# Second pass of a spectral block: x handed in twice (plain and turned), modes stored by row tile, loads tied to older stores

## The chip, the cores and the metric

One Trainium2 chip, one core of it. A core has TensorE (PE; its weight loads are listed apart as PEld), VectorE (DVE), ScalarE (ACT), GpSimd (POOL) and SyncE (SP), which run their own instruction streams and meet at semaphores, and 16 DMA engines, fed here by the queues of SP and ACT. The metric is device microseconds of the whole launch; lower is better.

## The reference, cut to what matters

`x` is 8 x 256 x 256 x 64 (batch, row, column, channel), float32, 134 MB. Two layers follow one another.

```
def gn(v): group norm over (row, column, 2 channels), no affine
x = x + silu(spectral0(gn(x)) + gn(x) @ W_res + b_res)   # 16 + 16 row modes x 16 column modes, mixed 64 -> 64
x = x + spectral1(gn(x))                                 # 16 + 16 row modes x 17 column modes, mixed 64 -> 64
spectral(v) = irfft2(mix(rfft2(v) cut to the low modes))
```

The transforms are matmuls with cosine and sine tables.

## The kernel before

The launch is five stages, one after the other.

1. `forward0` reads x once: forward transform of layer 0 and the sums of squares for its norm.
2. `mix_modes` ("m0"): 16 rounds, one per column mode, mix channels and write the mixed modes to DRAM (`y0`).
3. `pixels0`, the second pass: reads x again, makes layer 0's output for every pixel, stores it to DRAM (`x1`), and at the same time makes the forward transform of layer 1 from it.
4. `mix_modes` ("m1"): 17 rounds, writes `y1`.
5. `pixels1`: reads `x1`, adds layer 1's inverse transform, writes `out`.

A batch is 16 chunks (`PER`) of 16 image columns, 1 MB each: 128 partitions x 2 (`J`) x 1024 floats. A tile on chip holds rows on partitions and (column, channel) along the free axis.

**pixels0.** It runs batch by batch in two halves of 8 chunks; a half has 32 steps (`STEPS`), 4 per chunk: a chunk is two blocks (`a`) by two row halves (`j`), a step is 512 output columns. In each step PE

- turns the x of the next step (`turn`, L827): four 128x128 transposes against the identity into PSUM `pt`; DVE copies the result to SBUF `xt` (L1009), since the channel product needs channels on partitions;
- makes the inverse transform's last factor (`G.last`, L689) into `z`, and adds x times the scaled `W_res` with `xt` as stationary operand (L863).

ACT takes silu of `z` (L920), POOL adds it to x in place (L934), and SP stores the chunk to `x1` (L770). Six steps behind, PE makes the forward transform of the new chunk (`forward`, L837), ACT copies it out (`t_copy`, L904) and SP stores it to a scratch `t1` in two stores of 33 rows x 2 KB (L775); half a batch of it is loaded back turned (`u_load`, L782). In steps 20 and 28 PE makes layer 1's modes of the batch before, in two bursts (`burst`, L147). ACT squares the new chunk (L897); DVE sums one row half over columns (L973), POOL adds up the other (`collect`, L946).

The order in time is written out by hand: tables say in which step each piece comes (`sums_at`, `BURST_AT`, `AFTER`), and SP's program is one line of waits and issues. `Inverse.load` (L628) brings the mixed modes of the next batch, 16 loads per batch (4 row tiles of 32 partitions, 4 pieces each), issued in chunk 7 of a first half, and first needed in step 3 of the second half (`G.tensor`, L649). Each row tile gets all 64 channels and uses 16 of them. x has four chunk slots (`SLOTS`); a slot's next load is issued three chunks ahead, after the store of the chunk just finished has landed (L801).

**pixels1** keeps a whole batch of x1 chunks in SBUF (16 slots). `InverseWhole.load` (L1062) brings a batch's modes for two row tiles, each by a load of 32 rows and one of 2 rows (8448 B a row, all 64 channels, 32 of them used). They are issued two steps before PE needs them (L1086).

**The mix stages.** In each round ACT and SP issue four stores each of 16 KB (L482, L418; 16 partitions x 1 KB, whose DRAM side is 2 parts x 8 batches) and SP one of 4 KB; in m1 SP then issues the weights of the round four ahead (L586, 1 MB).

Of the kernel before, what the change touches and what calls it, by code (L numbers as in the profile page):

```python
# [40 lines left out]
class Layer:  # L41


    def __init__(self, ky, groups):
        self.KY = ky
        self.KYR = RI * ky
        self.NG = groups
        self.GP = P // groups
        self.RR = C // (groups * GC)
        self.S = KN * self.KYR  # L50
        self.R = ky
# [342 lines left out]
def mix_modes(nc, lay, tag, k, sq, spectrum, y_dram, wt, early=None):  # L394
# [5 lines left out]
    with Tiles(nc, tag) as t:  # L400
        xr = t.sb("xr", [P, 2, S, 4, B])
        ys = t.sb("ys", [P, YS, 2, 4 * C])
# [10 lines left out]
        STORES = 4 * 2 + 1  # L413
        with nc.Block() as block:
            @block.sync
            def _(sp):
# [4 lines left out]
                for r in range(R):  # L421
                    y = r % YS
                    sp.wait_ge(edged, 2 * (r + 1))
                    if r == 0 and lay is L0:
                        sp.wait_ge(biased, 2)
                    for g in range(4):
                        store(y_dram[:, :, r, 4 * g:4 * g + 4], ys[32 * g + B:32 * g + ROW, y, 0], y)
                    store(y_dram[:, :, r, 2 * S:], yh[B:ROW, y, 0:C], y)
# [7 lines left out]
            def _(pe):  # L436
# [12 lines left out]
                for r in range(R):  # L449
# [6 lines left out]
                    for m in range(4):  # L456
                        for part in range(2):
                            for g in range(4):
                                for half in range(2):
                                    rows = slice(half * C, (half + 1) * C)  # L460
                                    mm = nc.tensor.matmul(py[32 * g:32 * g + ROW, z, half, m * C:(m + 1) * C],
# [5 lines left out]
            def _(act):  # L467
                act.wait_ge(step, 6)
                nc.scalar.activation(st[:, SD], st[:, VAR], ACT.Sqrt).then_inc(root, 1)
                for r in range(R):  # L470
# [7 lines left out]
                    nc.scalar.activation(ys[0:ROW, y, 0, 0:C], py[0:ROW, z, 0, 0:C], ACT.Copy).then_inc(edged, 1)  # L478
                    nc.scalar.activation(ys[0:ROW, y, 1, 0:C], yh[0:ROW, y, 0:C], ACT.Copy, scale=-1.0).then_inc(edged, 1)
                    act.wait_ge(edged, 2 * (r + 1))  # L480
                    for g in range(4):
                        act.dma_start(y_dram[:, :, r, S + 4 * g:S + 4 * g + 4], ys[32 * g:32 * g + RI * B, y, 1]).then_inc(stored[y], 16)  # L482

            @block.vector
            def _(dve):
# [35 lines left out]
                for r in range(R):  # L521
# [9 lines left out]
                    if r == 0 and lay is L0:  # L531
                        dve.wait_ge(edged, 2)
                        dve.wait_ge(biased, 1)
                        nc.vector.scalar_tensor_tensor(out=ys[0:2 * B, 0, 0, 0:C], in0=bt[:], scalar=float(PIX),
                                                       in1=ys[0:2 * B, 0, 0, 0:C], op0=ALU.mult, op1=ALU.add).then_inc(biased, 1)
# [68 lines left out]
class Inverse:  # L604
# [14 lines left out]
    def load(self, sp, b):  # L619
# [16 lines left out]
    def channel(self, r, g):  # L636
        return g * (C // self.lay.NG) + GC * r

    def tensor(self, pe, r, b, half):
# [6 lines left out]
        for cc in range(GC):  # L646
            for g in range(lay.NG):
                rows = slice(lay.GP * g, lay.GP * g + lay.KYR)
                mm = self.nc.tensor.matmul(self.bank(r, g)[0:KG, cc * P:(cc + 1) * P], self.y[rows, :, self.channel(r, g) + cc],  # L649
# [61 lines left out]
def pixels0(nc, lay, k, x_dram, y_dram, x1_dram, t_dram, u_dram, spectrum, sq):  # L711
# [3 lines left out]
    SUB = 4  # L715
    with Tiles(nc, "b") as t:
        x = t.sb("x", [P, SLOTS, J, WC * C])
        sl = t.sb("sl", [P, SB, BANK])
        xt = t.sb("xt", [P, 2, BANK])
        q = t.sb("q", [P, BLK, J, BANK])  # L720
        part = t.sb("part", [P, 2 * SUB, C])
        red = t.sb("red", [P, WB + PER // SUB, C])
        ts = t.sb("ts", [P, 2, BANK])
        u = t.sb("u", [P, HALF, ROWS, C])
        pt = t.ps("pt", [P, BANK])
# [4 lines left out]
        names = ("turned", "turned_copied", "pixels", "silu", "added", "summed", "t_copied", "squared", "reduced", "pooled",  # L730
                 "folded", "final", "u_loaded", "modes", "kept", "tick")
        (turned, turned_copied, pixels, silu, added, summed, t_copied, squared, reduced, pooled,
         folded, final, u_loaded, modes, kept, tick) = (t.sem(n) for n in names)
        tab = k["cols_w1"][:].rearrange("p (a t m) -> p a t m", a=HALF, t=3)
        total = red[:, 0:WB].rearrange("p w c -> p (w c)")
        XIS = [range(0, KN // 2), range(KN // 2, KN)]
# [7 lines left out]
        BURST_AT = {20: 0, 28: 1}  # L744
        KEEP_AT = {21: 0, 29: 1}
        AFTER = {"forward": 6, "square0": 4, "square1": 6, "t_copy": 7, "reduce0": 7, "reduce1": 11, "fold": 11, "total": 12}
# [15 lines left out]
        with nc.Block() as block:  # L762
            @block.sync
            def _(sp):
                def load(b, n):
                    sp.dma_start(x[:, n % SLOTS], x_dram[b, n]).then_inc(loaded[n % SLOTS], 16)

                def x1_store(b, n):
# [15 lines left out]
                def body(b, half, after, new):  # L784
                    first, last = is_first(b), after is None
                    for s in range(UNIT):
                        n = UNIT * half + s
                        before = (b, n - 1) if n else (b - 1, PER - 1)
                        if s == UNIT - 1 and new is not None:
                            G.load(sp, new)  # L790
                        if not (first and n == 0):
                            x1_store(*before)
                            t_store(*before)
                        if s == 1 and not (first and half == 0):
                            u_load(b if half else b - 1, 1 - half)
                        if first and n == 0:
                            load(0, SLOTS - 1)
                        elif not (last and s + SLOTS - 1 >= UNIT):
                            sp.wait_ge(summed, PER * b + n)
                            sp.wait_ge(squared, 2 * (PER * b + n))  # L800
                            sp.wait_ge(x1_stored[(n - 1) % SLOTS], 4 * 16 * b + 16 * ((n - 1) // SLOTS) + 16)  # L801
                            ahead = n + SLOTS - 1
                            load(*((b, ahead) if ahead < PER else (b + 1, ahead - PER)))

                G.load(sp, 0)
                for n in range(SLOTS - 1):
                    load(0, n)
# [8 lines left out]
            def _(pe):  # L816
                G.first_tensor(pe)

                def turn(b, half, i):
                    n, (a, j) = UNIT * half + i // SB, divmod(i % SB, J)  # L820
                    if i % SB == 0:
                        pe.wait_ge(loaded[n % SLOTS], 16 * (PER // SLOTS) * b + 16 * (n // SLOTS) + 16)
                    step = SB * PER * b + STEPS * half + i
                    if not is_first(step):
                        pe.wait_ge(turned_copied, step)
                    for c in range(4):
                        tr = nc.tensor.transpose(pt[:, c * P:(c + 1) * P], x[:, n % SLOTS, j, a * BANK + c * P:a * BANK + (c + 1) * P], k["ident"][:])  # L827
                    tr.then_inc(turned, 1)
# [12 lines left out]
                def burst(v, n):  # L841
                    if n == 0:
                        pe.wait_ge(u_loaded, 32 * (v + 1))
                    else:
                        pe.wait_ge(kept, 2 * v + 1)
                    modes_of(nc, tp, u, tab, L1, XIS[n], True, True).then_inc(modes, 1)

                def body(b, half, after, new):
                    first, last = is_first(b) and half == 0, after is None
                    G.complete(pe, b, half)  # L850
                    for i in range(STEPS):
                        s, (a, j) = i // SB, divmod(i % SB, J)
                        step = SB * PER * b + STEPS * half + i
                        if i + 1 < STEPS:
                            turn(b, half, i + 1)
                        elif not last:
                            turn(b if half == 0 else b + 1, 1 - half, 0)
# [3 lines left out]
                        pe.wait_ge(turned_copied, step + 1)  # L861
                        for c in range(4):
                            mm = nc.tensor.matmul(z[:, i % 2, c * P:(c + 1) * P], xt[:, i % 2, c * P:(c + 1) * P], k["wscaled"][:, b],  # L863
# [404 lines left out]
```

## Time and profile before

| | |
|---|---|
| time, median of 3 runs | 2781.27 us (2780.61 to 2788.87) |
| the profiled execution | 2770.47 us, of it 2768.7 us from first to last instruction (span) |
| busy share of the span | PE 86%, PEld 59%, DVE 57%, POOL 44%, ACT 42% |
| data moved | 779.83 MB, 282 GB/s over the span |
| mean granted TensorE clock | 0.821 of full speed |

Busy shares are means over five stages with different limits, so the stages are read one by one. The DMA share is the mean busy share of the 16 DMA engines; one that is full all the time shows 1.0, and one that waits for another is not seen in the mean.

### The profile page before, as it was taken

To read this page: it belongs to the slowest core of one execution; us is meant where nothing else is said; L and a number is where in the kernel's file an instruction comes from. 1 tells how busy PE (TensorE), PEld (TensorE's weight loads), DVE (VectorE), ACT (ScalarE), POOL (GpSimd) and SP (SyncE) were. 2 spreads that over 40 slices of the span, in tenths; PEclk is the share of its full clock that TensorE was granted. 3 is DMA by queue.
4 is the path that set the end of the run, shared out by engine and by line. 5 is a ranking of instruction groups with operands and counts; after the bars stand their busy time and mean duration, and the time that the engine had idled before them with its cause. 6 is when DMAs were issued, how large, how long until landed. Compare 5 with 4: busy or idle time off the path is not lost. (4 is left out here: it accounts for less than half of the span.)

```text
span 2768.7 us, 61447 instructions
## 1 busy us (share of the span) xinstructions
PE 2381.0 (86%) x24678; PEld 1642.8 (59%) x24678; DVE 1570.9 (57%) x1725; ACT 1159.5 (42%) x1697; POOL 1212.2 (44%) x644
## 2 busy tenths in 40 slices
PE   6999996388989989989899899999547988899999
PEld 2665565266777767767777677777434444444443
DVE  5988883265656656556566565665323444444445
ACT  5887771155545545455455454555111111111110
POOL 5876770056756657666576566768100000000000
PEclk9999996589999999999999999999755555555555
DMA  9998892448777777777776877777559999999998
GB/s 393 346 366 306 323 372 116 125 141 238 246 218 241 237 226 235 227 231 247 213 257 214 241 241 224 245 239 233 197 178 389 393 396 393 399 417 410 400 402 349
DMA packets 137910, 779.83 MB, mean 282 GB/s; under 512 B 18784, under 2 KB 40962, under 8 KB 50434
## 3 DMA queue, kind: packets, MB, share of 16 engines
q1 hardware_dynamic: 135258, 773.86, 79.6%
q8 instruction: 188, 3.08, 0.4%
q10 hardware_dynamic: 2376, 2.16, 0.2%
q14 instruction: 88, 0.72, 0.1%
HBM read 485.76 MB, written 290.20 MB: 280 GB/s over the span
## 5 line engine op out<-in xcount | busy, mean ns | idle before, releaser
L934 POOL TENSOR_TENSOR b_x<-b_x,b_sl 128x1024 f32<-128x1024 f32 x256 | 606.1, 2368 | 585.3 <-ACT b_sl L920 585.0
L1009 DVE COPY b_xt<-b_pt 128x512 f32<-128x512 f32 x512 | 353.9, 691 | 382.0 <-PE b_pt L827 335.2
L863 PEld LDWEIGHTS b_z<-k_wscaled,b_xt 128*128 128x128 f32 x4096 | 545.5, 194 | 21.9
L920 ACT ACTIVATE b_sl<-b_z 128x512 f32<-128x512 f32 x512 | 305.4, 597 | 577.3 <-PE b_z L863 563.0
L863 PE MATMUL b_z<-k_wscaled,b_xt 128*128 (+1 forms) x4096 | 545.9, 276 | 0.0
L1189 DVE TENSOR_TENSOR x_x<-x_x,p_z 128x1024 f32<-128x1024 f32 x256 | 312.8, 1222 | 372.0 <-PE p_z L1113 372.0
L1113 PE MATMUL p_z<-p_g,k_inv_h 33*128 33x512 f32 x1024 | 460.8, 1078 | 1.2 <-ACT p_g L1094 1.2
L827 PE MATMUL b_pt<-k_ident,b_x 128*128 128x128 f32 x2048 | 328.8, 284 | 124.0 <-DVE b_xt L1009 121.6
L827 PEld LDWEIGHTS b_pt<-k_ident,b_x 128*128 128x128 f32 x2048 | 230.1, 143 | 242.2 <-DVE b_xt L1009 148.5
L1094 ACT ACTIVATE p_g<-p_pg 128x512 f32<-128x512 f32 x128 | 76.0, 597 | 586.7 <-PE p_pg L1086 503.8
L946 POOL TENSOR_TENSOR b_red<-b_red,b_q 128x512 f32<-128x512 f32 x248 | 316.9, 1278 | 0.3
L332 POOL TENSOR_TENSOR a_red<-a_red,a_q 128x1024 f32<-128x1024 f32 x120 | 288.7, 2406 | 46.2 <-ACT a_q L294 37.4
L897 ACT ACTIVATE b_q<-b_x 128x1024 f32<-128x1024 f32 x256 | 269.7, 1054 | 81.9 <-POOL b_x L934 38.5
L242 PE MATMUL a_tp<-w_arena,k_rows_h 128*64 128x512 f32 x1024 | 261.0, 615 | 25.2 <-DMA w_arena<-in_x 25.2
L354 DVE TENSOR_REDUCE a_red<-a_q 128x64 f32<-128x1024 f32 x128 | 261.8, 2051 | 30.6 <-ACT a_q L294 29.3
L1113 PEld LDWEIGHTS p_z<-p_g,k_inv_h 33*128 33x128 f32 x1024 | 141.4, 313 | 231.7 <-DVE x_x L1189 157.8
L294 ACT ACTIVATE a_q<-w_arena 128x2048 f32<-128x2048 f32 x128 | 247.5, 1934 | 69.4 <-DVE a_red L354 48.0
L666 DVE SCALAR_TENSOR_TENSOR b_g<-b_g,k_signs,b_pg 34x512 fp32r<-34x512 f32 x256 | 191.2, 751 | 136.5 <-ACT b_g L661 130.6
L973 DVE TENSOR_REDUCE b_part<-b_q 128x64 f32<-128x512 f32 x256 | 262.7, 1057 | 8.4 <-ACT b_q L897 5.0
L1086 PEld LDWEIGHTS p_pg<-k_inv_w,p_y 34*64 34x64 f32 x4096 | 156.0, 247 | 164.5 <-issue 164.4
L837 PE MATMUL b_tp<-b_x,k_rows_h 128*64 128x512 f32 x1024 | 250.2, 609 | 3.1 <-POOL b_x L934 3.1
L689 PE MATMUL b_z<-b_g,k_inv_h 98*128 98x512 f32 x512 | 246.8, 482 | 0.0
(77 smaller groups left out, 1835.6 us busy)
## 6 DMA issues: line engine op xcount, KB each, us to landing
w_arena<-in_x SPq DMA_DIRECT2D x128, 1024.0 KB, 6.0
b_x<-in_x SPq DMA_DIRECT2D x128, 1024.0 KB, 6.7
x<-b_x SPq DMA_DIRECT2D x128, 1024.0 KB, 8.8
x_x<-x SPq DMA_DIRECT2D x128, 1024.0 KB, 10.0
out<-x_x SPq DMA_DIRECT2D x128, 1024.0 KB, 7.7
m_w<-in_w SPq DMA_DIRECT2D x17, 1024.0 KB, 10.5
b_y<-y SPq DMA_DIRECT2D x64, 264.0 KB, 9.4
t<-b_ts SPq DMA_DIRECT2D x256, 66.0 KB
```

What stands on the lines that cost most here:

```text
L332: nc.gpsimd.tensor_tensor(total, total, q[:, s % 2, 1], ALU.add).then_inc(pooled, 1)
L354: nc.vector.tensor_reduce(red[:, s], q[:, s % 2, 0].rearrange("p (w c) -> p c w", c=C), AX.X, ALU.add).then_inc(reduced, 1)
L827: tr = nc.tensor.transpose(pt[:, c * P:(c + 1) * P], x[:, n % SLOTS, j, a * BANK + c * P:a * BANK + (c + 1) * P], k["ident"][:])
L863: mm = nc.tensor.matmul(z[:, i % 2, c * P:(c + 1) * P], xt[:, i % 2, c * P:(c + 1) * P], k["wscaled"][:, b], start=False, stop=True, skip_ ...
L897: nc.scalar.activation(q[:, a], x[:, s % SLOTS, :, cols(a)], ACT.Square).then_inc(squared, 1)
L920: nc.scalar.activation(sl[:, i % SB], z[:, i % 2], ACT.Silu).then_inc(silu, 1)
L934: nc.gpsimd.tensor_tensor(here, here, sl[:, J * a:J * (a + 1)], ALU.add).then_inc(added, 1)
L946: nc.gpsimd.tensor_tensor(total, total, q[:, a, 1], ALU.add).then_inc(pooled, 1)
L973: nc.vector.tensor_reduce(part[:, 2 * (s % SUB) + a], q[:, a, 0].rearrange("p (w c) -> p c w", c=C), AX.X, ALU.add).then_inc(reduced, 1)
L1009: nc.vector.tensor_copy(xt[:, i % 2], pt[:]).then_inc(turned_copied, 1)
L1113: mm = self.nc.tensor.matmul(z[:, a], self.k["inv_h1"][rows, j * P:(j + 1) * P], self.g[rows, half, WB * n:WB * (n + 1)], start=True, stop ...
L1189: nc.vector.tensor_tensor(here, here, z[:, j].rearrange("p a n -> p (a n)"), ALU.add).then_inc(added, 1)
```

## The change

- x is handed in a second time, turned on the host (`in_xt`): the transposes on PE and the copies on DVE go, and pixels0 loads each chunk's turned form in two loads of 512 KB (128 partitions x 4 KB) into 8 block slots; a slot is loaded again when its pixels are done (`xt_next`).
- The x load of chunk n + 1 is issued at the top of SP's chunk n, behind the landing of the store of chunk n - 3 (`LAG`); the plain x is now first needed by POOL's add, which waits for it. `u_load` moves from chunk 1 to chunk 2 of a half.
- The mixed modes are stored as [part, batch, mode, row tile, row, channels of the tile]: a row tile loads its own channels alone, a quarter of the bytes in layer 0 and half in layer 1. The stores of the mix stages become 16 x 4 x 256 B (layer 0) or 16 x 2 x 512 B (layer 1); the loads of pixels0 have (2 parts, 16 modes) as their outer counts in DRAM; those of pixels1 are four of 17 rows (4224 B a row).
- The first loads of modes are split between SP's and ACT's queues.
- Modes of layer 1 have a PSUM bank of their own (`sx`, in place of `pt`) and are made in eight pieces in steps 16 to 19 and 24 to 27.
- DVE sums both row halves (1024 in place of 512 elements an instruction); POOL's `collect` goes.

```diff
 class Inverse
-        self.y = t.sb("y", [P, KG, C])
+        self.y = t.sb("y", [P, KG, lay.CG])
-    def load(self, sp, b):
+    def load(self, sp, b, tiles):
-        src = self.y_dram[b].rearrange("i y r c -> (i y) r c")
-        for g in range(lay.NG):
+        for g in tiles:
+            src = self.y_dram[:, b, :, g]
...
-                sp.dma_start(y[:, dst:dst + rows.stop - rows.start], src[:, rows]).then_inc(self.loaded, 16)
+                sp.dma_start(y[:, dst:dst + rows.stop - rows.start], src[:, :, rows]).then_inc(self.loaded, 16)
 def pixels0
+    TSLOTS, LAG = 8, 3
-        xt = t.sb("xt", [P, 2, BANK])
+        xt = t.sb("xt", [P, TSLOTS, J, BANK])
+                def xt_next(b, n, a):
+                    v, m = divmod(BLK * (PER * b + n) + a + TSLOTS, BLK * PER)
+                    if v < B:
+                        sp.wait_ge(pixels, J * (BLK * (PER * b + n) + a + 1))
+                        xt_load(v, m // BLK, m % BLK)
                     for s in range(UNIT):
+                        v, ahead = divmod(PER * b + n + SLOTS - LAG, PER)
+                        if v < B and not (first and n < LAG):
+                            used = PER * b + n - LAG
+                            sp.wait_ge(summed, used + 1)
+                            sp.wait_ge(squared, 2 * (used + 1))
+                            sp.wait_ge(x1_stored[used % SLOTS], 16 * (used // SLOTS) + 16)
+                            load(v, ahead)
+                        if s == 2 and not (first and half == 0):
+                            u_load(b if half else b - 1, 1 - half)
                         if s == UNIT - 1 and new is not None:
-                            G.load(sp, new)
+                            G.load(sp, new, range(lay.NG))
                             x1_store(*before)
+                        xt_next(b, n, 0)
                             t_store(*before)
-                        if s == 1 and not (first and half == 0):
-                            u_load(b if half else b - 1, 1 - half)
...
+                        xt_next(b, n, 1)
...
-                    for c in range(4):
-                        tr = nc.tensor.transpose(pt[:, c * P:(c + 1) * P], x[:, n % SLOTS, j, a * BANK + c * P:a * BANK + (c + 1) * P], k["ident"][:])
...
-                        nc.vector.tensor_copy(xt[:, i % 2], pt[:]).then_inc(turned_copied, 1)
 class InverseWhole
-            for part in (slice(0, 32), slice(32, lay.KYR)):
-                sp.dma_start(self.y[lay.GP * g + part.start:lay.GP * g + part.stop, 0:ROWS], src[part]).then_inc(self.loaded, 16)
+            for i in range(RI):
+                first = lay.GP * g + lay.KY * i
+                sp.dma_start(self.y[first:first + lay.KY, 0:ROWS], self.y_dram[i, b, :, g]).then_inc(self.loaded, 16)
 def build
-    y1 = scratch("y1", [B, RI, L1.KY, ROWS, C])
+    y1 = scratch("y1", [RI, B, L1.KY, L1.NG, ROWS, L1.CG])
```

## Rows read from the trace of the kernel before

**Rows 1.** Windows, by stage: window, us, busy by engine (count), clock, DMA share, GB/s.
```profile
0.00:430.00 430.00, 388.95 (x3452) 237.68 (x3453) 334.05 (x219) 314.12 (x313) 297.26 (x132) 0.96 0.90 350
...
540.00:1957.00 1417.00, 1267.91 (x11492) 1015.95 (x11492) 853.21 (x1078) 741.88 (x1153) 914.93 (x512) 0.97 0.76 230
1957.00:2080.00 123.00, 54.82 (x2446) 48.47 (x2446) 37.28 (x85) 14.13 (x53) 0.00 (x0) 0.58 0.50 175
2080.00:2769.00 689.00, 620.10 (x5120) 297.43 (x5120) 312.75 (x256) 76.02 (x128) 0.00 (x0) 0.50 0.98 397
```

**Rows 2.** Timeline of SP in pixels0, two batches' mode loads: start, us, what.
```profile
810.43 8.72 SPq L628 DMA_DIRECT2D b_y<-y  x16
...
988.20 8.45 SPq L628 DMA_DIRECT2D b_y<-y  x16
```

**Rows 3.** Timeline of PE in pixels0, two steps: start, us, what.
```profile
814.31 0.48 PE L689 MATMUL b_z<-b_g,k_inv_h 98*128 98x512 f32 x1
...
815.87 0.48 PE L689 MATMUL b_z<-b_g,k_inv_h 98*128 98x512 f32 x1
...
817.17 1.94 PE L837 MATMUL b_tp<-b_x,k_rows_h 128*64 128x512 f32 x8
```

**Rows 4.** The page, costliest groups: busy us, mean ns of one | idle before.
```profile
L1009 DVE COPY b_xt<-b_pt 128x512 f32<-128x512 f32 x512 | 353.9, 691 | 382.0 <-PE b_pt L827 335.2
...
L827 PE MATMUL b_pt<-k_ident,b_x 128*128 128x128 f32 x2048 | 328.8, 284 | 124.0 <-DVE b_xt L1009 121.6
...
L354 DVE TENSOR_REDUCE a_red<-a_q 128x64 f32<-128x1024 f32 x128 | 261.8, 2051 | 30.6 <-ACT a_q L294 29.3
```

**Rows 5.** DMA view of pixels0, 700 to 1800 us: issues, KB each, us to landing.
```profile
DMA packets 55232, 257.51 MB, mean 234 GB/s; under 512 B 7896, under 2 KB 20568, under 8 KB 27936
...
b_x<-in_x SPq DMA_DIRECT2D x100, 1024.0 KB, 6.7
x<-b_x SPq DMA_DIRECT2D x100, 1024.0 KB, 8.8
t<-b_ts SPq DMA_DIRECT2D x200, 66.0 KB
b_y<-y SPq DMA_DIRECT2D x48, 264.0 KB, 10.0
...
b_y<-y SPq DMA_DIRECT2D x24, 8.0 KB, 10.9
b_u<-t SPq DMA_DIRECT2D x12, 0.2 KB, 6.5
```

**Rows 6.** DMA view of the whole span: ACT's queue (packets, MB, share) and its issues.
```profile
q10 hardware_dynamic: 2376, 2.16, 0.2%
...
y<-m_ys ACTq DMA_DIRECT2D x132, 16.0 KB
```

**Rows 7.** Timeline of SP in m1, the stores of three rounds.
```profile
1991.83 2.45 SPq L418 DMA_DIRECT2D y<-m_ys  x4
...
2015.08 2.66 SPq L418 DMA_DIRECT2D y<-m_ys  x4
...
2057.73 4.81 SPq L418 DMA_DIRECT2D y<-m_ys  x4
```

**Rows 8.** Timeline of SP in pixels1, two batches' mode loads.
```profile
2225.24 1.59 SPq L1062 DMA_DIRECT2D p_y<-y  x4
...
2310.49 1.62 SPq L1062 DMA_DIRECT2D p_y<-y  x4
```

**Rows 9.** Line 1062: who waited for it, us and times.
```profile
  PE p_pg L1086: 73.7, 8
```

**Rows 10.** Timeline of PE at the start of pixels0, its first work.
```profile
540.18 2.04 PE L649 MATMUL b_pg<-k_inv_w,b_y 32*98 32x128 f32 x32 [28.67 <-DMA b_y<-y]
```

**Rows 11.** Windows inside pixels0, columns as in Rows 1.
```profile
823.90:827.30 3.40, 0.37 (x2) 0.38 (x3) 0.69 (x1) 0.00 (x0) 1.19 (x1) 0.50 0.98 193
...
840.90:844.30 3.40, 2.20 (x18) 1.92 (x17) 1.81 (x3) 2.69 (x5) 1.73 (x2) 1.00 0.79 327
```

More of the change, by code:

```diff
@@ L413, in mix_modes, with mode, groups, to @@
         STORES = 4 * 2 + 1
+        def mode(row, m):
+            return row.rearrange("p (g m c) -> p m g c", g=NG, m=4)[:, m]
+        def groups(row):
+            return row.rearrange("p (g n) -> p g n", g=NG)
+        def to(r, first, n):
+            return y_dram[:, r, :, first:first + n].rearrange("q g m c -> q g (m c)")
         with nc.Block() as block:
@@ L784, in body @@
                 def body(b, half, after, new):
-                    first, last = is_first(b), after is None
+                    first = is_first(b)
                     for s in range(UNIT):
@@ L788, in body @@
                         before = (b, n - 1) if n else (b - 1, PER - 1)
+                        v, ahead = divmod(PER * b + n + SLOTS - LAG, PER)
[7 more added lines that the diff above has]
+                            u_load(b if half else b - 1, 1 - half)
                         if s == UNIT - 1 and new is not None:
-                            G.load(sp, new)
+                            G.load(sp, new, range(lay.NG))
                         if not (first and n == 0):
                             x1_store(*before)
+                        xt_next(b, n, 0)
+                        if not (first and n == 0):
                             t_store(*before)
-                        if s == 1 and not (first and half == 0):
-                            u_load(b if half else b - 1, 1 - half)
[L796 to L807, printed above, removed]
+                        xt_next(b, n, 1)
+                G.load(sp, 0, range(0, lay.NG, 2))
+                for m in range(TSLOTS):
+                    xt_load(0, m // BLK, m % BLK)
+                    if m % BLK:
+                        load(0, m // BLK)
                 units_in_line(sp, body)
@@ L839, in forward, with mode @@
                     mm.then_inc(summed, 1)
-                def burst(v, n):
-                    if n == 0:
+                def mode(v, n, i):
+                    if i == 0:
                         pe.wait_ge(u_loaded, 32 * (v + 1))
-                    else:
-                        pe.wait_ge(kept, 2 * v + 1)
-                    modes_of(nc, tp, u, tab, L1, XIS[n], True, True).then_inc(modes, 1)
+                        if not (is_first(v) and n == 0):
+                            pe.wait_ge(kept, 2 * v + n)
+                    xis = range(KN // 2 * n + 2 * i, KN // 2 * n + 2 * i + 2)
+                    mm = modes_of(nc, sx[:, 2 * i * L1.KYR:], u, tab, L1, xis, i == 0, i == 3)
+                    if i == 3:
+                        mm.then_inc(modes, 1)
                 def body(b, half, after, new):
@@ L853, in body @@
                         step = SB * PER * b + STEPS * half + i
[L854 to L857, printed above, removed]
+                        if j == 0:
+                            m = BLK * (UNIT * half + s) + a
+                            pe.wait_ge(xt_loaded[m % TSLOTS], 16 * (BLK * PER // TSLOTS) * b + 16 * (m // TSLOTS) + 16)
                         if not (isinstance(step, int) and step < 2):
@@ L866, in body @@
                         for _, c in due(["forward"], i, first):
[L867 to L870 removed]
                             forward(b, half, c)
[L872 to L874 removed]
+                        if i in MODES_AT and half == 0 and not first:
+                            mode(b - 1, *MODES_AT[i])
                         if i in sums_at and not last:
                             G.tensor(pe, sums_at[i], after, 1 - half)
[L878 removed]
                 units(pe, body)
@@ L882, in _ @@
                         forward(B - 1, 1, c)
-                pe.wait_ge(t_copied, NCH)
-                burst(B - 1, 0)
-                burst(B - 1, 1)
+                for n, i in MODES_AT.values():
+                    mode(B - 1, n, i)
             @block.scalar
             def _(act):
+                G.load(act, 0, range(1, lay.NG, 2))
                 G.first_scalar(act)
@@ L1004, in body @@
                     for i in range(STEPS):
-                        step = SB * PER * b + STEPS * half + i
-                        dve.wait_ge(turned, step + 1)
-                        if not (isinstance(step, int) and step < 2):
-                            dve.wait_ge(pixels, step - 1)
-                        nc.vector.tensor_copy(xt[:, i % 2], pt[:]).then_inc(turned_copied, 1)
                         if i in low_at and not last:
```

121 lines of the change are left out of this document (44 added, 77 removed).

## The prediction, made before the changed kernel was run

> **What bounds the kernel now.** I read the stage windows first [rows 1]: pixels0 takes 1417 us of the 2768.7, pixels1 689, m1 123. In pixels0 the reader should see that no engine is full: PE is busy 1267.9 of 1417 us (89%), the DMA engines 76%. The costliest groups say what PE's gaps are [rows 4]: of 124.0 us in which PE sat idle before a transpose, 121.6 ended with DVE's copy of the turned x. So transposes, copies and their handshake set pixels0's pace, with the DMA engines three quarters full beside them. A batch's period is read from the loads of modes that open it: 988.20 - 810.43 = 177.8 us [rows 2].
>
> pixels1 is the other way round: DMA share 0.98 at 397 GB/s, which is 405 GB/s at a full share, 25.3 GB/s an engine, 2.59 us for 1 MB [rows 1]. Yet PE waits there for one transfer, the loads of modes: 73.7 us in 8 waits, 9.2 each [rows 9]. They are issued two steps ahead, behind stores and loads in the same rings, in a period of 2310.49 - 2225.24 = 85.3 us [rows 8]. In m1 the rounds come every (2015.08 - 1991.83)/5 = 4.65 us at first and (2057.73 - 2015.08)/8 = 5.33 later [rows 7].
>
> **How many DMA engines a transfer gets** decides more here than the transposes, and the packet counts tell it. ACT's queue has 132 stores of 16 rows each and 2376 packets [rows 6]: 132 x 16 = 2112 are data, 264 are left, 2 a store: one small closing packet per engine that takes part, so two engines carry a store whose outer counts are (2, 8) in DRAM and 16 on chip. In pixels0 the window has 7896 packets under 512 B [rows 5]. 24 loads of modes of 32 rows x 256 B make 768; 100 x loads, 100 x1 stores, 96 loads of modes (those of 248 KB, not shown, are 24 too) and 12 of u, at 16 closing packets each, make 4928; 2200 are left, 11 for each of the 200 `t` stores, whose outer count is 33. All three fit one rule: the largest number up to 16 that divides the outermost count of both sides (2 and 16: 2; 33: 11; 32 or 128: 16). By it the new loads of pixels0, (2, 16) in DRAM on 32 partitions, run on 2 engines, and those of pixels1, 17 rows, on 1. The Trainium skill states this rule ("DMA: Bandwidth & Descriptors", section "Why a DMA increments its semaphore by 16 and not by 1"), and the trace agrees wherever it can be counted (2 and 11); no row here shows a count of 17. If 17 rows spread over all engines, pixels1 would lose nothing, the rival "spread" below.
>
> **The change, part by part.**
>
> *Transposes and copies gone.* Without a transpose a step is 817.17 - 815.87 = 1.30 us of PE, with one 815.87 - 814.31 = 1.56 [rows 3]: 0.26 x 64 = 16.6 us a batch come off 1267.9/8 = 158.5, so 142 us of PE stay; taking the whole 328.8/8 = 41 us of the group off [rows 4] gives 117. PE alone would allow 117 to 142 us a batch, if nothing else bound it. The 15 us a batch of waits for DVE go too.
>
> *Turned x loaded.* This adds 16.8 MB a batch, 16 x 2.59 = 41.4 us of all engines. What the batch then asks of engines 0 and 1 (I take it that transfers on 2 use the same two):
> - x, x1 and turned x: 48 x 2.59 = 124.3 us;
> - `t`: 32 stores of 66 KB, 2.16 MB on 11 engines at 25.3 GB/s: 7.8 us;
> - `u`: 2.16 MB in pieces of 256 B: between 5.3 (bytes at 405 GB/s) and 13 (two landings of 6.5 [rows 5]); I take 7, nearer to the bytes, since a landing holds latency too;
> - modes: a quarter of (8 x 264 + 4 x 248 + 4 x 8) KB is 0.80 MB on two engines: 15.9 us, no less than the 7.9 us that 3.2 MB now take on sixteen.
>
> The sum is 155 us. How full do rings stay? forward0, also with four slots, has a share of 0.90, pixels1 with 16 slots 0.98 [rows 1]; I take 0.94, between, because turned x has four chunks of lead. 155/0.94 = 165 us a batch, against 177.8: **-12.8 x 8 = -102 us**. Bounds: 155/0.98 = 158, -157 us; and, if every transfer keeps the engine time that it has now in a queue that starts and stops, 0.76 x 177.8 + 41.4 - 7.9 + 15.9 = 184.5, +54 us. Nearer to the first, since starts vanish in a queue that does not run dry. With 142 of PE under 165 of DMA, PE is no longer the bound.
>
> *Modes' wait inside pixels0.* The 16 loads are issued over 8.5 us [rows 2], occupy two engines 16 us behind whatever is queued, and are needed 7 steps later, 7 x 165/64 = 18 us. PE will stop some 10 us a batch. It costs nothing while the DMA engines are the bound, since turned x and stores pile up behind meanwhile; 142 + 10 stays under 165. If the cover is gone, it costs 8 x 10 = 80 us. [...]
>
> *DVE and POOL.* A reduce of 1024 elements takes 2051 ns [rows 4]; 32 a batch are 66 us, about 33 more than the halves now, less 64 x 0.69 = 44 of copies. DVE (853/8 = 107), ACT (93) and POOL (114, less `collect`) [rows 1] all lie under 165: nothing.
>
> *SP's new order.* The x load of chunk n+1 waits for the store of chunk n-3; behind this wait stand the store of chunk n-1, two turned loads and `t`. The store was issued some 1.5 chunks earlier, 15 us, and lands in 8.8 [rows 5]: nothing. If it lands after 15 us, everything behind it on SP slips; that is the rival "unfed". Two more issues a chunk, 0.5 us each at the loads' rate [rows 2], are nothing to SP. `u` one chunk later is still long before step 16: nothing.
>
> *pixels1's modes.* 4 x 17 x 4224 B = 287 KB on one engine are 11.4 us; now the first engines have at most 6 rows of 8448 B, 2.0 us. The wait of 9.2 [rows 9] becomes 18.6 by this, +9.4; by the work of engine 0, 32 x 2.59 + 11.4 = 94.3 against a period of 85.3, +9.0; if part of the queue ahead drains during the longer wait, perhaps +5. I take **+8 x 8 = +64 us** (bounds: +40 to +75; spread over 16 engines, half the bytes, -1 x 8).
>
> *m1's stores.* Two engines now carry all stores, beside every load of weights; on 16 the later rounds should keep the early pace: 8 x (5.33 - 4.65) = 5.4, **-6 us** (0 to -10). In m0 nothing else is queued: nothing. Issue cost of a store with a third count: nothing, bound +0.2 us x 4 x 33 = +26, an estimate from the spread of four issues, 2.45 to 4.81 us [rows 7].
>
> *Start of pixels0.* PE now waits 28.67 us for the first modes [rows 10]. Two engines need 15.9 us where sixteen needed 7.9; SP's and ACT's queues feed the same two engines, so the split saves issue time alone: **+5 us** (0 to +10).
>
> *Modes in eight pieces*: the same matmuls: nothing (0 to -3 a batch, hidden by DMA).
>
> Sum: -102 + 64 - 6 + 5 = -39 us. The span goes from 2768.7 to 2730, the profiled execution from 2770.5 to 2731; the median of the runs lies 11 us above that execution, so 2781 - 39 = **2742**.
>
> **Rivals.**
> - *Unfed rings* (slower). The DMA share in pixels0 stays at forward0's 0.90 or less, because x still has four slots and every transfer waits for engines 0 and 1. The price: at 0.90 a batch takes 172 us, -45, total 2781 - 45 + 63 = 2799; at 0.85, 182 us, +36, total 2880. It decides from 170 us a batch (a share of 0.91), where the gain no longer pays for pixels1. For it: a 1 MB load lands in 6.7 us although it needs 2.59 [rows 5]. Against it: pixels1's 0.98.
> - *Spread*: the rule fails for 17 rows and for (2, 16). Then engines 0 and 1 have 155 - 15.9 + 2.0 = 141 us; 150 at 0.94, -222, with pixels1 -8, m1 -6 and start -3: 2542. Against it: the counts of 2 and 11.
> - *Half clock*: stops for modes and DMA keep the clock at half through pixels0; 142 us of PE become up to 284 a batch, +850 us. Against it: the 1.00 at 2.20 of 3.40 [rows 11].
>
> **How the numbers follow.** The forecast (158 to 169 us a batch, 2685 to 2775) 0.46; around its edge with unfed, within 8 us of no change, 0.09; unfed 0.33; spread 0.10; half clock 0.02. About 0.3% is what a measurement can tell from no change. Faster: 0.46 + 0.10 = 0.56; same 0.09; slower 0.33 + 0.02 = 0.35. Unfed at 0.87 gives 178 us a batch, about 2845. The range 2650 to 2845 leaves out spread (0.10), half clock and the worst of unfed (0.08).
>
> **What would show it.** pixels0: period of its modes' loads near 165 us, DMA share above 0.85, no transposes, PE waiting for DMA, one stop a batch before L649. pixels1: period near 93 us, the wait for modes near 17 us each, DMA share below 0.98. m1: rounds at 4.65 us to the end. Packet counts: 17 data packets and one closing packet per mode load in pixels1. Wrong if pixels1 keeps 85 us, or if pixels0's period is above 170.

## The result, and the profile after

The changed kernel takes 2661.05 us (median; 2658.24 to 2666.95) against 2780.94 for the kernel before on the same chip: ratio 0.9567 [0.9541, 0.9594]. The forecast was 2742; the sign held, but the gain is 120 us where 39 were forecast. The profiled execution has a span of 2656.4 us, 112.3 less than before. By the points at which SP issues the first loads or weights of each stage, it lies here:

| stretch | before | after | difference | forecast |
|---|---|---|---|---|
| to pixels0's first load of modes (forward0, m0) | 522.6 | 509.2 | -13.4 | 0 |
| pixels0, to m1's first weights | 1452.8 | 1297.4 | -155.4 | -102 + 5 |
| m1, to pixels1's first load of modes | 104.2 | 89.1 | -15.1 | -6 |
| pixels1, to the end | 689.1 | 760.7 | +71.6 | +64 |

The stage windows of the changed kernel (columns as in [rows 1]):

```profile
0.00:430.00 430.00, 389.00 (x3428) 237.15 (x3428) 334.10 (x219) 314.08 (x313) 296.92 (x132) 0.96 0.91 349
430.00:509.20 79.20, 43.20 (x2199) 36.07 (x2195) 33.69 (x88) 13.40 (x50) 0.00 (x0) 0.56 0.23 65
509.20:1804.00 1294.80, 1098.59 (x9654) 846.38 (x9654) 730.14 (x567) 712.87 (x1153) 603.62 (x256) 0.91 0.89 344
1804.00:1895.00 91.00, 40.31 (x2242) 35.52 (x2240) 34.30 (x83) 14.12 (x53) 0.00 (x0) 0.54 0.67 225
1895.00:2657.00 762.00, 598.87 (x5120) 276.16 (x5120) 313.33 (x257) 76.01 (x128) 0.00 (x0) 0.50 0.87 356
```

pixels0 has turned from PE (89%) to DMA: 0.76 became 0.89, PE fell to 85%, and the clock is 0.91, so nothing halved it. pixels1 went the other way, from a share of 0.98 to 0.87.

**pixels0.** The window from its third load of modes to the last, five batches in full swing, for the kernel before and then the one after; length over five is the period:

```profile
810.43:1698.70 888.27, 797.14 (x7347) 640.01 (x7344) 534.58 (x675) 462.07 (x721) 571.87 (x321) 0.98 0.78 233
```

```profile
774.14:1553.48 779.34, 688.53 (x6058) 530.28 (x6057) 456.29 (x356) 443.54 (x721) 377.14 (x160) 0.93 0.92 357
```

177.7 us a batch became 155.9, at a DMA share of 0.92 and a clock of 0.93. Next PE's steps in the timeline [rows 3], the first work at the start [rows 10], and from the page the group of POOL's adds and that of the inverse transform's first factor:

```profile
807.84 0.49 PE L703 MATMUL b_z<-b_g,k_inv_h 98*128 98x512 f32 x1
...
808.99 0.48 PE L703 MATMUL b_z<-b_g,k_inv_h 98*128 98x512 f32 x1
...
810.12 0.47 PE L703 MATMUL b_z<-b_g,k_inv_h 98*128 98x512 f32 x1
```

```profile
534.45 2.04 PE L663 MATMUL b_pg<-k_inv_w,b_y 32*98 32x128 f32 x32 [32.63 <-DMA b_y<-y]
```

```profile
L948 POOL TENSOR_TENSOR b_x<-b_x,b_sl 128x1024 f32<-128x1024 f32 x256 | 603.6, 2368 | 764.5 <-DMA b_x<-in_x 400.2
...
L663 PE MATMUL b_pg<-k_inv_w,b_y 32*98 32x128 f32 x2048 | 108.6, 354 | 108.8 <-DMA b_y<-y 98.2
```

A step is 1.13 to 1.15 us (1.30 was forecast). POOL now idles 400 us for x. PE waits 98.2 us for modes, 32.6 of them at the start and (98.2 - 32.63)/7 = 9.4 a batch after it. In the DMA view [rows 5] landings have become longer:

```profile
x<-b_x SPq DMA_DIRECT2D x71, 1024.0 KB, 13.5
b_xt<-in_xt SPq DMA_DIRECT2D x140, 512.0 KB, 11.5
b_x<-in_x SPq DMA_DIRECT2D x70, 1024.0 KB, 12.2
```

**The mix stages.** The store lines of ACT (times in ns: minimum, median, maximum of an issue), first of the kernel before, with SP's own stores, then after, then SP's stores of three rounds of m1 [rows 7], the first, the tenth and the last of 17:

```profile
L482 ACTq DMA_DIRECT2D y<-m_ys x132: 579/710/1196, 446.8 to 2072.0; - x132
...
L418 SPq DMA_DIRECT2D y<-m_ys x132: 567/575/2389, 447.1 to 2071.6; - x132
```

```profile
L496 ACTq DMA_DIRECT2D y<-m_ys x132: 310/445/1885, 447.5 to 1891.0; - x132
```

```profile
1817.98 2.43 SPq L432 DMA_DIRECT2D y<-m_ys  x4
...
1855.98 2.66 SPq L432 DMA_DIRECT2D y<-m_ys  x4
...
1889.64 1.78 SPq L432 DMA_DIRECT2D y<-m_ys  x4
```

An issue takes ACT 445 ns in place of 710. In m0 a round is 3.85 us (SP's stores run from 447.78 to 505.50 in 15 rounds) where it was 4.68, and ACT's timeline shows why, first before, then after: the copy that opens the next round starts 0.10 to 0.11 us behind the fourth store and waits for nothing ("issue"), so ACT goes round without a pause but for 0.82 us of DVE's, and its four issues are part of the round.

```profile
498.57 3.12 ACTq L482 DMA_DIRECT2D y<-m_ys  x4
501.80 0.38 ACT L475 ACTIVATE m_yh<-m_py 128x256 f32<-128x256 f32 x1 [3.25 <-issue]
```

```profile
501.79 2.02 ACTq L496 DMA_DIRECT2D y<-m_ys  x4
503.91 0.38 ACT L489 ACTIVATE m_yh<-m_py 128x256 f32<-128x256 f32 x1 [2.16 <-issue]
```

In m1 a round is (1855.98 - 1817.98)/9 = 4.22 us at first and (1889.64 - 1855.98)/7 = 4.81 later, 4.48 on average; before it was (2069.78 - 1986.75)/16 = 5.19. There ACT's next copy waits for PE, so the issues alone do not make the round (see e5).

**pixels1.** SP's loads of modes [rows 8] and who waited for them [rows 9]:

```profile
2062.39 2.07 SPq L1050 DMA_DIRECT2D p_y<-y  x4
...
2155.78 2.52 SPq L1050 DMA_DIRECT2D p_y<-y  x4
```

```profile
  PE p_pg L1074: 161.9, 8
```

The period is 93.4 us where it was 85.3, the wait 20 us a batch where it was 9.2.

### The profile page after: what moved, and what is told of

Its sections match the earlier page's. It is cut to its first block and busy times, and to the rows that moved or that the text cites. A ratio compares the mean times of both kernels' runs of the same rounds, so it can differ in the third digit from the quotient of the medians.

```text
span 2656.4 us, 55515 instructions
## 1 busy us (share of the span) xinstructions
PE 2170.0 (82%) x22630; PEld 1431.3 (54%) x22630; DVE 1445.6 (54%) x1213; ACT 1130.5 (43%) x1697; POOL 900.5 (34%) x388
## 3 DMA queue, kind: packets, MB, share of 16 engines
q1 hardware_dynamic: 177312, 886.13, 85.3%
## 5 line engine op out<-in xcount | busy, mean ns | idle before, releaser
L881 PEld LDWEIGHTS b_z<-k_wscaled,b_xt 128*128 128x128 f32 x4096 | 562.4, 199 | 23.5
L967 DVE TENSOR_REDUCE b_part<-b_q 128x64 f32<-128x1024 f32 x256 | 499.8, 1960 | 117.7 <-ACT b_q L908 113.2
L881 PE MATMUL b_z<-k_wscaled,b_xt 128*128 (+1 forms) x4096 | 562.3, 282 | 0.0
L703 PE MATMUL b_z<-b_g,k_inv_h 98*128 98x512 f32 x512 | 259.1, 506 | 67.7 <-ACT b_sl L931 46.6
L1074 PE MATMUL p_pg<-k_inv_w,p_y 34*64 34x64 f32 x4096 | 145.9, 329 | 162.8 <-DMA p_y<-y 161.9
L295 ACT ACTIVATE a_q<-w_arena 128x2048 f32<-128x2048 f32 x128 | 247.4, 1933 | 70.2 <-DVE a_red L355 48.3
L1074 PEld LDWEIGHTS p_pg<-k_inv_w,p_y 34*64 34x64 f32 x4096 | 134.7, 217 | 253.6 <-issue 253.6
L854 PE MATMUL b_tp<-b_x,k_rows_h 128*64 128x512 f32 x1024 | 258.2, 626 | 6.6 <-POOL b_x L948 6.5
L663 PE MATMUL b_pg<-k_inv_w,b_y 32*98 32x128 f32 x2048 | 108.6, 354 | 108.8 <-DMA b_y<-y 98.2
L703 PEld LDWEIGHTS b_z<-b_g,k_inv_h 98*128 98x128 f32 x512 | 100.5, 196 | 167.9 <-issue 80.9
L675 ACT ACTIVATE b_g<-b_pg 64x512 fp32r<-64x512 f32 x256 | 148.4, 585 | 41.7 <-PE b_pg L663 41.7
## 6 DMA issues: line engine op xcount, KB each, us to landing
b_x<-in_x SPq DMA_DIRECT2D x128, 1024.0 KB, 12.2
x<-b_x SPq DMA_DIRECT2D x128, 1024.0 KB, 13.4
```

The source lines that it names most:

```text
L703: return self.nc.tensor.matmul(z, self.k["inv_h"][:, j * P:(j + 1) * P], self.g[0:KG, half, w:w + WB], start=True, stop=True, skip_group_c ...
L967: nc.vector.tensor_reduce(part[:, BLK * (s % SUB) + a], q[:, a].rearrange("p j (w c) -> p c (j w)", c=C), AX.X, ALU.add).then_inc(reduced, 1)
L1074: mm = self.nc.tensor.matmul(self.bank(r, g)[RP * a:RP * (a + 1), cc * n:(cc + 1) * n], self.y[rows, :, self.GC * r + cc], self.k["inv_w1" ...
```

## The experiments

Four theories were tried. *One engine*: in pixels1 the 17-row loads sit on one engine. *Pair*: in pixels0 engines 0 and 1, with 155 us of work a batch by the prediction's sum, set the period. Rivals of the pair: the *mean* of the sixteen engines (about 143 us, 0.92 of the period), PE with its handshakes, or the circuit of an x slot. *Issue*: the mix stages are paced by what their stores cost to issue. Ratios are against the kernel before.

**e1: pixels1's 17 rows cut into 16 and 1.**

```diff
-                sp.dma_start(self.y[first:first + lay.KY, 0:ROWS], self.y_dram[i, b, :, g]).then_inc(self.loaded, 16)
+                for part in (slice(0, 16), slice(16, lay.KY)):
+                    sp.dma_start(self.y[first + part.start:first + part.stop, 0:ROWS], self.y_dram[i, b, part, g]).then_inc(self.loaded, 16)
...
```

> The changed kernel with one edit: in pixels1 each load of 17 rows of modes is cut into 16 rows and 1 row. Theory (the 17 rows ride on one DMA engine): 16 rows spread over 16 engines, so 11.4 us of one engine become about 1; PE's waits for modes in pixels1 fall from 161.9 us in 8 to 60 to 80, and the whole from 2661 to 2575 to 2595. Rival (the wait is long because the loads stand in a full queue, or because each row tile's rows are short): waits stay above 140 us and the time within 10 us of 2661.

2573.11 us, ratio 0.9261 [0.9229, 0.9292]. The window of pixels1, and the waiters:

```profile
1894.60:2567.00 672.40, 598.18 (x5120) 275.41 (x5120) 312.64 (x256) 76.03 (x128) 0.00 (x0) 0.50 0.98 403
```

```profile
  PE p_pg L1075: 73.4, 8
```

Twice the issues, and 88 us come back, 2 us more than the expected range has: the share is 0.98 again, the waits are those of before. The packets of SP's queue over the whole run (packets, MB, share), of the changed kernel and then of e1, show the engines:

```profile
q1 hardware_dynamic: 177312, 886.13, 85.3%
```

```profile
q1 hardware_dynamic: 177824, 886.13, 87.9%
```

The 32 loads bring 512 packets more with the same rows, 16 a load: by the prediction's count of closing packets a load of 17 rows had one, on one engine, and its two parts have 16 + 1. One engine was the cause, not the wait's place or the bytes; with half the bytes of modes the stage is now 17 us shorter than before.

**e2: pixels0's loads of modes cut by part**, 16 rows each, so that all engines share them.

```diff
-            src = self.y_dram[:, b, :, g]
-            y = self.y[lay.GP * g:lay.GP * g + lay.KYR]
+            for i in range(RI):
+                src = self.y_dram[i, b, :, g]
+                first = lay.GP * g + lay.KY * i
+                y = self.y[first:first + lay.KY]
...
```

> The changed kernel with one edit: in pixels0 each load of modes is cut by part, 16 rows each, so that it should run on 16 engines in place of 2 (32 loads a batch in place of 16). Theory (engines 0 and 1 set the pace of pixels0): the period falls from 156.5 us to 143 to 148, where PE's 142 us come near, PE's waits for modes in pixels0 (98.2 us in 8, 32.6 of it at the start) mostly go, total 2560 to 2600. Rival A (the chain load of x, add, store sets the pace, whatever engines carry the modes): period 153 to 157, total 2640 to 2665. Rival B (16 more issues hold SP's queue up): slower than 2665.

2620.83 us, ratio 0.9432 [0.9398, 0.9467]. Five batches in full swing, and PE's waits for modes:

```profile
751.76:1521.36 769.60, 690.39 (x6058) 530.37 (x6057) 456.36 (x356) 444.80 (x720) 376.80 (x160) 0.94 0.94 361
```

```profile
  PE b_pg L665: 42.5, 8
```

```profile
q1 hardware_dynamic: 180912, 886.14, 86.9%
```

The packets of SP's queue grow by 3600 for its 120 loads, 30 a load: 2 closing packets became 2 x 16. The pair's work falls from 155 to 141 by this cut (15.9 off, 2.0 on, as in the prediction's rival "spread"), the period only from 155.9 to 153.9. These five batches are 10 of the 40 us; 7 come from the batch before them (159.9 became 153.2), 15 from the start of pixels0 (from its first to its second load of modes 105.1 us become 89.7), 7 from its end. The total lies between the theory's range and that of rival A, and the expected 143 to 148 failed: a second limit lies just under the first.

**e3: both cuts.**

> Both edits of the two other runs together: loads of 16 rows in pixels1 and in pixels0. If both theories hold, the gains add: 2475 to 2535. If only the one on pixels1 holds: 2565 to 2595. If neither: 2650 to 2665.

2541.53 us, ratio 0.9161 [0.9114, 0.9208]. Five batches in full swing, and pixels1:

```profile
751.45:1525.52 774.07, 694.62 (x6059) 533.08 (x6058) 456.46 (x356) 444.65 (x720) 376.75 (x160) 0.93 0.94 360
```

```profile
1863.00:2537.00 674.00, 598.61 (x5120) 275.84 (x5120) 312.92 (x257) 75.98 (x128) 0.00 (x0) 0.50 0.98 402
```

154.8 us a batch in pixels0, 674 in pixels1: the gains add but for 8 of 128 us, which lies within the interval, and the total is 6.5 us above the range for both. It is the fastest version that was run and leaves nothing out, 0.9161/0.9567 = 0.958 of the changed kernel.

**e4: the kernel before, with its modes' DRAM order turned to [part, batch]**, so that a store's 16 rows have one outer count; its loads are cut by part, with all 64 channels.

```diff
-    y0 = scratch("y0", [B, RI, L0.KY, ROWS, C])
+    y0 = scratch("y0", [RI, B, L0.KY, ROWS, C])
...
-                        store(y_dram[:, :, r, 4 * g:4 * g + 4], ys[32 * g + B:32 * g + ROW, y, 0], y)
+                        store(y_dram[:, r, 4 * g:4 * g + 4], ys[32 * g + B:32 * g + ROW, y, 0], y)
...
```

> The kernel before with the two outer counts of the modes' DRAM layout swapped, (part, batch) in place of (batch, part), all else as before: a store of modes has 16 rows of 1 KB as one outer count, on 16 engines in place of 2; the loads are cut by part (16 rows, and 1 row for the 17th) as they no longer merge. Theory (a store whose DRAM side has one outer count is issued faster, 0.45 in place of 0.65 us, and ACT's four issues a round set the pace of the mix stages): rounds of 3.6 to 3.9 us in m0 and m1 in place of 4.6 and 5.2, 25 to 30 us off, total 2745 to 2760. Rival (the shorter rounds of the changed kernel come from the smaller pieces or from the strided order on chip, not from the outer counts): rounds stay at 4.6, total 2770 to 2790.

2847.53 us, ratio 1.0212 [1.0169, 1.0256]: some 2% slower, against the expected total. ACT's stores, and SP's in m0's first and last round:

```profile
L482 ACTq DMA_DIRECT2D y<-m_ys x132: 351/442/1806, 448.6 to 2149.3; - x132
```

```profile
448.87 2.75 SPq L418 DMA_DIRECT2D y<-m_ys  x4
...
504.62 1.69 SPq L418 DMA_DIRECT2D y<-m_ys  x4
```

In m0 what it was built for came out: with the same bytes the issue takes 442 ns and a round (504.62 - 448.87)/15 = 3.72 us, so the order of the modes in DRAM, by itself, brings m0's gain. In m1 it did not: with the same issues a round takes 4.93 us on average, where 3.6 to 3.9 were expected and 5.19 stood before. The loss is in pixels0, 188.4 us a batch, with 32 loads a batch of 16 rows x 8448 B. Five batches in full swing, SP's issuing of one batch's loads, and PE's stop behind it:

```profile
820.63:1762.80 942.17, 811.87 (x7346) 645.76 (x7343) 534.62 (x675) 461.81 (x721) 571.54 (x321) 0.96 0.79 220
```

```profile
1009.35 17.43 SPq L629 DMA_DIRECT2D b_y<-y  x32
```

```profile
1029.80 1.11 PE L828 MATMUL b_pt<-k_ident,b_x 128*128 128x128 f32 x4 [10.07 <-issue]
```

PE's waits for modes, 70.2 us in 3, lie outside these batches, 37.0 of them at the start. Within them SP stands 17.4 us in issuing where 8.5 were enough for 16 loads [rows 2], and behind that PE stops for 8.6 to 10.3 us in each batch, where the kernel before stops for 5.8 to 6.3. That the one makes the other was not tested.

**e5: the modes' layout alone**; pixels0 turns x on PE as before.

> The changed kernel with pixels0's transposes, copies, x loads and order of the kernel before; only the modes' layout, their loads and their stores are the new ones. Theory (the stores' issue time sets m0 and m1, one engine sets pixels1, the transposes set pixels0): the start of pixels0 13 us earlier, m1 15 us shorter, pixels1 72 us longer, and pixels0 at 178 us a batch plus what PE waits for modes on two engines, 0 to 10 us a batch: 2825 to 2905 us. Rival (part of pixels0's gain comes from the modes' loads, half the bytes): pixels0 under 175 us a batch, under 2805 us.

2814.85 us, ratio 1.0114 [1.0088, 1.0139].

```profile
803.28:1674.31 871.03, 795.75 (x7356) 635.14 (x7353) 534.73 (x675) 461.62 (x722) 572.48 (x322) 0.99 0.71 224
```

174.2 us a batch, 3.5 under before, so the rival is right by a little on the period; the total lies between the two ranges. PE's wait for modes in pixels1 is 160.8 us in 8. The layout alone loses 1.1%; on top of it turned x is worth 0.9567/1.0114 = 0.946.

m1 took 100.7 us, 3.5 less than before, where 15 less were expected. Its rounds last 5.28 us on average here, 4.48 in the changed kernel and 4.2 in e1, e3, e6 and e10, all with the same m1 and an issue of 445 to 447 ns. So the new stores set m0's pace, which lies at 3.7 to 3.9 us a round in every run with them, but not m1's, and the changed kernel's -15.1 there is not shown to be theirs. What makes m1 differ stays open.

**e6, e7, e8: what holds e3 at 154.8 us.** Each changes one thing in e3. e6 issues the x load half a chunk earlier (its block of waits stands behind `xt_next(b, n, 0)`):

```diff
-    TSLOTS, LAG = 8, 3
+    TSLOTS, LAG = 8, 2
```

e7 cuts the turned loads to 16 of 128 partitions, e8 leaves out half of the channel products:

```diff
-                    sp.dma_start(xt[:, m % TSLOTS], xt_dram[b, n, :, a]).then_inc(xt_loaded[m % TSLOTS], 16)
+                    some = slice(0, P if is_first(b) and BLK * n + a < TSLOTS else 16)
+                    sp.dma_start(xt[some, m % TSLOTS], xt_dram[b, n, some, a]).then_inc(xt_loaded[m % TSLOTS], 16)
```

```diff
-                        for c in range(4):
+                        for c in range(2):
```

> The kernel with both cuts (2541.5 us, pixels0 at 151 to 153 us a batch), with the x load of chunk n+2 issued in the middle of chunk n, where that of chunk n+1 was issued at its start: half a chunk more of lead, waiting for the store of the chunk two back. Theory A (the circuit of an x slot, load, add, store, load, over four slots sets the pace; GpSimd idles 355 us of 950 for x): pixels0 falls to 143 to 148 us a batch, 2475 to 2515 us. Theory B (DMA engines 0 and 1 or all sixteen are the bound): GpSimd waits less, the period stays within 2 us, 2525 to 2560. Rival C: SyncE now stands behind a store that lands 13.5 us after its issue, with a chunk every 9.6 us, and everything behind it slips: over 2560.

> The kernel with both cuts, in which every load of turned x after the first eight brings 16 of its 128 partitions (the rest of the tile keeps older values, so the pixels are computed from other data): 36 us a batch less for every DMA engine, all instructions the same. Theory (DMA sets pixels0's pace): the period falls to what PE needs with its stops, 142 to 146 us a batch, 2470 to 2505 us, DMA share near 0.75. Rival (PE with its handshakes sets it): period stays at 150 to 153, 2530 to 2555.

> The kernel with both cuts, in which pixels0 multiplies two of the four columns of w of each step (half of the 1x1 products are left out): 64 x 0.5 us = 33 us a batch less of PE, all transfers the same. Theory (DMA sets the pace): period within 3 us of 151 to 153, 2520 to 2560 us, unless the granted clock falls. Rival (PE sets it): period falls towards 130 us or to DMA's 147, 2370 to 2510.

2546.17 us, ratio 0.9155 [0.9137, 0.9174]; 2451.55, 0.8804 [0.8777, 0.8832]; 2508.5, 0.9023 [0.8997, 0.905]. Five batches of each, in this order:

```profile
750.62:1534.42 783.80, 695.77 (x6058) 537.02 (x6057) 456.31 (x356) 444.86 (x720) 376.47 (x160) 0.93 0.93 357
```

```profile
744.75:1458.02 713.27, 671.81 (x6060) 521.42 (x6059) 457.67 (x356) 443.27 (x720) 378.92 (x160) 0.97 0.84 287
```

```profile
740.55:1499.44 758.89, 597.33 (x4781) 401.75 (x4781) 455.26 (x356) 441.72 (x721) 375.52 (x160) 0.89 0.95 368
```

e6 gives 156.8, with a total in theory B's range, but it does not decide on the circuit: in the windows of five batches POOL idles 283 us for x in e3 and 282 in e6, for SP now waits 211 us in 50 waits for the stores that must land before its x loads, where e3 has 22 us in 9. An earlier place in SP's order does not help; whether the four slots hold the pace is not shown. e7 gives 142.7, as expected (its total lies 18 us under the range): 36 us less for every DMA engine bring 12.1, and then PE, 94% busy, is the next limit. (POOL's idle time for x halves too, to 142 us, so a shorter circuit of the slots is part of what e7 changes.) e8 gives 151.8: PE is busy 19.5 us a batch less, not 33, at a clock of 0.89 in place of 0.93, and that brings 3.0; the total falls under the theory's range and just into the rival's by 17 us at the start and end of the stage. So e3 is held mostly by the DMA side, the transfers or the slots that wait for them, at a share of 0.94 to 0.95; what keeps the last 5% stays open.

**e9 and e10: the pair itself.** The changed kernel, with pixels0's loads of modes made once more into a tile that nothing reads; in e9 in their own form, in e10 cut to 16 rows and twice as many. These lines run once for each of eight chunks of a first half, so twice for each row tile `g`:

```diff
...
+                    for dst, n in ((0, ROWS), (ROWS, KG // 2 - ROWS)):
+                        sp.dma_start(more[lay.GP * g:lay.GP * g + lay.KYR, dst:dst + n], y_dram[:, b, :, g, 0:n]).then_inc(again[g], 16)
```

```diff
...
+                    for i in range(RI):
+                        first = lay.GP * g + lay.KY * i
+                        for dst, n in ((0, ROWS), (ROWS, KG // 2 - ROWS)):
+                            sp.dma_start(more[first:first + lay.KY, dst:dst + n], y_dram[i, b, :, g, 0:n]).then_inc(again[g], 16)
```

> The changed kernel, with pixels0's loads of modes made once more a batch, in the same form (two outer rows, 32 partitions), one or two a chunk through the first half, into a tile that nothing reads. By the count of the prediction this is 15.9 us a batch more for engines 0 and 1, and 2 us more on the mean of sixteen. Theory A (one pair of engines carries all these loads and is the bound, 155 us of work in 156.5): the period rises to 170 to 175 us, 2765 to 2810 us. Theory B (the mean of the sixteen engines is the bound, 144 us of work at a share of 0.92; the pair is not full, or the loads do not sit on one pair): 157 to 161 us, 2662 to 2695 us.

> The same added loads cut by part, 16 partitions with one outer row count, twice as many: 7.9 us a batch more for each of the sixteen engines. Theory A (the pair is the bound): its work grows by 7.9, period 163 to 167 us, 2715 to 2745 us. Theory B (the mean is the bound): the mean grows by 7.9 as well, 7.9/0.92 = 8.6 us, 163 to 167 us, 2715 to 2745 us. Both give the same, so this run is the measure of what 8 us on the whole ring costs, beside which the other run is read. Rival C (PE with its stops sets the period, DMA has room): 157 to 160 us, 2660 to 2690.

2792.89 us, ratio 1.0036 [1.0014, 1.0059]; 2698.4, 0.97 [0.9684, 0.9716]. Five batches of e9, then of e10:

```profile
794.87:1657.80 862.93, 698.51 (x6057) 539.24 (x6054) 454.98 (x355) 444.02 (x719) 376.06 (x160) 0.90 0.85 327
```

```profile
784.68:1590.70 806.02, 687.82 (x6062) 529.10 (x6060) 456.34 (x356) 443.67 (x721) 376.54 (x161) 0.93 0.92 350
```

SP's packets, of e9 and then of e10:

```profile
q1 hardware_dynamic: 181664, 892.55, 82.1%
```

```profile
q1 hardware_dynamic: 185504, 892.57, 85.4%
```

Against the 177312 of the changed kernel these are 4352 for 128 added loads, 34 each (32 rows and 2 closing packets), and 8192 for 256, 32 each (16 and 16): two engines and sixteen. The same bytes cost 16.7 us a batch on two engines (15.9 was the count) and 5.3 on sixteen, with twice the issues, so it is not SP's issuing. In e9 the period grew while the mean share fell to 0.85. That is the pair: theory A; B allowed e9 at most 161 us. PE's stops for modes grew too, from 7.4 to 15.6 us a batch in these windows, but with PE's 139.7 us of work they make only 155 of e9's 172.6.

The 7.9 us that e10's expectation gives to sixteen engines do not follow from the prediction's sum: by its 405 GB/s the 0.80 MB are 2.0 us. The measured 5.3 lie between, under the range of both theories, and what makes them more than 2.0 stays open. The work of engines 0 and 1 by the prediction's sum, with 2.0 us for modes on sixteen engines, beside the period:

| kernel | work of the pair, us | period, us | ratio |
|---|---|---|---|
| e9 | 155 + 15.9 = 171 | 172.6 | 0.99 |
| after | 155 | 155.9 | 0.99 |
| e10 | 155 + 2.0 = 157 | 161.2 | 0.97 |
| e2 | 155 - 15.9 + 2.0 = 141 | 153.9 | 0.92 |

The sum goes by bytes and takes `u` at 7 us out of 5.3 to 13, so its level is rough; the step from the changed kernel to e9, 15.9 counted and 16.7 measured, does not hang on that.

## Why the forecast missed, step by step

**The share of 0.94 in pixels0 failed.** "The sum is 155 us" was right, and so was the pair; "I take 0.94, between" was not. By that sum the pair works 0.99 of the period, which came out at 155.9 us, under the forecast's own lower bound of 158. forward0's 0.90 and pixels1's 0.98 are means over sixteen engines, and the step read a mean as if it told how full the fullest engine can be. In the changed kernel the mean is 0.92 and the pair is full, as e9 shows. So this term was -155 for the stage, not -97; that is 58 of the 73 us by which the span was missed. That -155 lies so near the -157 of the lower bound is luck: eight equal batches of 155.9 us would have been -174. The batches from the second load of modes to the last brought 123 us, the start and the end of the stage 32.

**"In m0 nothing else is queued: nothing" failed.** m0 lost 13.4 us where 0 was forecast. Its round was itself made of stores: four on ACT at 710 ns against 445 are 1.06 us, the rounds fell by 0.84, and ACT's timeline shows the issues on the path. "Issue cost of a store with a third count: nothing" held (445 ns with it, 442 without in e4); what the step left without a price is the form that went, 2 x 8 rows. That this form is slow to issue, and that the issue does not wait for its two engines, is argued: SP's stores in it took 567 ns at the least and 575 in the median, nearly the same each time. e4 changed both together.

**"On 16 the later rounds should keep the early pace" failed in m1.** The step saw the later rounds stretch under the weights [rows 7]; in the changed kernel they still do, 4.22 and then 4.81 us. The stage fell by 15.1 us where 6 were forecast, but by 3.5 in e5 with the same stores, so the runs show no size for this term.

**What held.** pixels1: +64 forecast, +71.6 measured; engine 0's work by the sum, 94.3 us, stands against a period of 93.4 (1% more than it can hold, so rough is the sum), and e1 takes the whole loss back. The start: +5, and PE's first wait grew by 32.63 - 28.67 = 4.0. PE's stop before L663: "some 10 us a batch", 9.4 measured, and free as forecast, since e2 takes most of these waits away and the period moves by 2.0. PE alone: 142 us was the upper end of its bounds, and e7 runs at 142.7.

**The rivals.** *Unfed rings* fell: the mean share is 0.92 in full swing and the period 155.9 us, far under the 170 from which it was to decide, though x lands in 12.2 us, later than the 6.7 of before. *Spread* fell by the packets of e1 and e2, 17 rows on one engine and 2 x 16 on two, and by e9: two-engine loads share one pair. *Half clock* fell: 0.93 in full swing.

The median fell by 120 and the span by 112: the profiled execution of before lay 11 us under its median, that of after 3.

## What to carry to other kernels

Where transfers run on different numbers of DMA engines, add up the work of the busiest engine: where a few engines carried more than the rest (the changed kernel's pixels0 and pixels1, and e9), the period was that sum within 1%, while the mean share showed 0.85 to 0.92. An odd row count can be worth a second transfer: 16 + 1 rows in place of 17 gave back 88 us of 2661. Look at how long an issue takes on an engine that also computes: the order of a scratch array in DRAM decided it in m0.

## What the runs showed that was not expected

- A store of 16 partitions x 1 KB takes ACT 710 ns to issue when its DRAM side is 2 x 8 rows, and 442 when it is 16 (e4, same bytes); SP's loads of modes of 2 x 16 rows took 583 ns at the least and 590 in the median (e5), those of 16 rows 302 and 420 (e3).
- The Trainium skill ("DMA: Bandwidth & Descriptors", section "Why a DMA increments its semaphore by 16 and not by 1") says that a transfer from these queues which uses few engines uses the lowest-numbered ones. The runs agree in so far as loads from SP on two engines use the same two each time: they cost the period 16.7 us for 15.9 of added work (e9), which they could not if they were dealt round. Which numbers the two have, no run shows.
- Cutting loads to 16 rows is not always a gain: in e4 rows of 8448 B in 32 loads a batch cost 10.7 us a batch more (188.4 against 177.7).
